# Reordering the two output halves of an LSTM step on TensorE, VectorE and ScalarE

## What was changed

TensorE takes the first output half through all four slices of the state, and then the second. It waits for the second half of the state before the third slice of the first output half. On ScalarE the tanh of the second half's gates comes ahead of the tanh of the first half's cell. On VectorE the RNN's high part goes ahead of the second sum, the second half's gate products and cell go ahead of the first half's state, and `add_y1` goes between the two parts of that state. No arithmetic is added or removed.

```diff
--- before.py
+++ after.py
@@ -206,16 +206,14 @@
             def recurrent0(t, states, weights):
 
                 pe.wait_ge(seed0_done, t + 1)
-                for k_half in range(HALVES):
-                    if t:
-                        pe.wait_ge(h0_ready[k_half], t)
-                    for half in range(HALVES):
-                        cols = slice(half * COLSH, (half + 1) * COLSH)
-                        for k in range(k_half * SUBH, (k_half + 1) * SUBH):
-                            for part in weights:
-                                last = tiles(rec0_ps[t % 2][half][:, 0:COLSH], states[:, k], lambda q: part[:, k, q, cols])
-                        if k_half == HALVES - 1:
-                            last.then_inc(rec0_done[half], 1)
+                for half in range(HALVES):
+                    cols = slice(half * COLSH, (half + 1) * COLSH)
+                    for k in range(SUB):
+                        if t and half == 0 and k % SUBH == 0:
+                            pe.wait_ge(h0_ready[k // SUBH], t)
+                        for part in weights:
+                            last = tiles(rec0_ps[t % 2][half][:, 0:COLSH], states[:, k], lambda q: part[:, k, q, cols])
+                    last.then_inc(rec0_done[half], 1)
 
             def input1(r, half):
 
@@ -436,18 +434,22 @@
                     turn0(0, t)
                     add0(0, n)
                     turn0(1, t)
+                if rnn_state:
+                    state1_high(s - 1)
+                if lstm:
+                    add0(1, n)
                     gate_products(0, n)
-                    add0(1, n)
                     cell(0, n)
                 if rnn_state:
-                    state1_high(s - 1)
-                    add_y1(s - 1)
                     state1_low(s - 1)
                 if lstm:
+                    gate_products(1, n)
+                    cell(1, n)
                     state_high(0, n)
-                    gate_products(1, n)
+                if rnn_state:
+                    add_y1(s - 1)
+                if lstm:
                     state_low(0, n)
-                    cell(1, n)
                     state_high(1, n)
                     state_low(1, n)
                 if rnn:
@@ -494,6 +496,21 @@
                     act.wait_ge(turned1_done, s)
                 own = (mask_scaled[1] if s else mask)[:, s % PAIR:s % PAIR + 1]
                 nc.scalar.activation(rec1_ps, in1_ps[s // PAIR % 2], ACT.Copy, scale=own).then_inc(seed1_done, 1)
+
+            def gates(half, t):
+                act.wait_ge(pre0_done[half], t + 1)
+                nc.scalar.activation(gates_cell[:, half, 0:GATES].rearrange("p g n -> p (g n)"), pre0[half],
+                                     ACT.Tanh, scale=unscale[0][:, :] if t else 0.5).then_inc(gates_done[half], 1)
+
+            def o_half(half, t):
+                act.wait_ge(gates_done[half], t + 1)
+                nc.scalar.activation(o_scaled[:, half], gates_cell[:, half, 2], ACT.Copy, bias=H_SCALE / 2,
+                                     scale=H_SCALE / 2).then_inc(o_scaled_done[half], 1)
+
+            def tanh_cell(half, t):
+                act.wait_ge(cell_done[half], t + 1)
+                nc.scalar.activation(tanh_c[half], gates_cell[:, half, GATES], ACT.Tanh,
+                                     scale=0.5).then_inc(tanh_c_done[half], 1)
 
             act.wait_ge(b0_in, 16)
             double(g_columns(b0_sb[:, :].rearrange("p (q c) -> p q c", q=1))).then_inc(b0_doubled, 1)
@@ -540,17 +557,12 @@
                     act.wait_ge(seed1_done, s + 1)
                     bias1(s // 2 + 2)
                 if t < STEPS:
-                    for half in range(HALVES):
-                        act.wait_ge(pre0_done[half], t + 1)
-                        nc.scalar.activation(gates_cell[:, half, 0:GATES].rearrange("p g n -> p (g n)"), pre0[half],
-                                             ACT.Tanh, scale=unscale[0][:, :] if t else 0.5).then_inc(gates_done[half], 1)
-
-                        act.wait_ge(gates_done[half], t + 1)
-                        nc.scalar.activation(o_scaled[:, half], gates_cell[:, half, 2], ACT.Copy, bias=H_SCALE / 2,
-                                             scale=H_SCALE / 2).then_inc(o_scaled_done[half], 1)
-                        act.wait_ge(cell_done[half], t + 1)
-                        nc.scalar.activation(tanh_c[half], gates_cell[:, half, GATES], ACT.Tanh,
-                                             scale=0.5).then_inc(tanh_c_done[half], 1)
+                    gates(0, t)
+                    o_half(0, t)
+                    gates(1, t)
+                    tanh_cell(0, t)
+                    o_half(1, t)
+                    tanh_cell(1, t)
 
 
 def kernel(x, cond_1024, L0_cond_Wx, L0_cond_Wh, L0_cond_b, L1_cond_Wx, L1_cond_Wh, L1_cond_b):
```

## The computation

```python
# LSTM, per step t; a has 4 * 512 columns
a = x[:, t] @ Wx0 + b0 + h @ Wh0
i, f, o, g = sigmoid(a_i), sigmoid(a_f), sigmoid(a_o), tanh(a_g)
c = f * c + i * g
h = o * tanh(c)
y0[:, t] = x[:, t] + h
# RNN, per step t
h1 = tanh(h1 @ Wh1 + y0[:, t] @ Wx1 + b1)
y[:, t] = y0[:, t] + h1
```

## Baseline

| what | value |
|---|---|
| median of three runs | 2323.71 us |
| lowest, highest | 2322.61, 2323.74 us |
| profiled execution: time, span | 2324.58, 2322.7 us |
| TensorE matmul busy | 2276.7 us (98%) |
| TensorE weight load busy | 1545.2 us (67%) |
| VectorE busy | 1894.1 us (82%) |
| ScalarE busy | 1664.3 us (72%) |
| mean granted TensorE clock | 0.99 |
| share of the chain that ended last | TensorE 95%, VectorE 2%, ScalarE 1% |

### One profiled run, no edit

How to read it: one execution, slowest core, us unless ns; L and a number is a source line. 1 busy time by engine, 2 the same in 40 slices (tenths; PEclk the granted TensorE clock), 3 DMA queues, 4 the chain that set the end, 5 groups by cost and what they waited for, 6 DMA issues and landing times.

```text
span 2322.7 us, 150617 instructions
## 1 busy us (share of the span) xinstructions
PE 2276.7 (98%) x65564; PEld 1545.2 (67%) x65564; DVE 1894.1 (82%) x10283; ACT 1664.3 (72%) x5662; POOL 1.8 (0%) x10
## 2 busy tenths in 40 slices
PE   5999999999999999999999999999999999999997
PEld 2666666666666666666666666666666666666665
DVE  5888888888888888888888888888888888888886
ACT  4777777777777777777777777777777777777775
POOL 0000000000000000000000000000000000000000
PEclk7999999999999999999999999999999999999999
DMA  5000000000000000000000000000000000000000
GB/s 206 8 20 20 23 18 22 13 18 22 23 18 14 22 18 22 22 18 13 18 23 22 18 22 14 18 22 22 18 13 22 18 22 18 22 14 18 22 14 12
DMA packets 16738, 54.03 MB, mean 23 GB/s; under 512 B 2256, under 2 KB 2384, under 8 KB 14800
## 3 DMA queue, kind: packets, MB, share of 16 engines
q1 hardware_dynamic: 16080, 44.41, 5.4%
HBM read 27.62 MB, written 16.78 MB: 19 GB/s over the span
## 4 chain that ended last, share of the span: by engine, by line
PE 95%; DVE 2%; ACT 1%; issue 1%; POOL 0%; DVEq 0%; ACTq 0%; POOLq 0%
PE rec_ps L178 39%; PE in_ps L178 37%; PE rnn_ps L178 19%; ACT wh_part L476 1%; DVE largest_slice L279 0%; DVE turned L355 0%; DVE uv L367 0%; ACT gates_cell L545 0%; DVE h_parts L383 0%; DVE gate_ps L361 0%; DVE h_parts L391 0%; DVE pre_sb L361 0%; DVE gates_cell L372 0%; DVE h_full L384 0%; ACT tanh_c_sb L552 0%
## 5 line engine op out<-in xcount | busy, mean ns | idle before, releaser
L178 PE MATMUL rec_ps<-wh_part,h_parts 128*32 128x256 f16 x32704 | 1011.1, 274 | 6.6 <-DVE h_parts L391 5.5
L178 PE MATMUL in_ps<-wx_sb,x_sb 128*32 128x512 f32 x8192 | 972.1, 594 | 22.7 <-ACT wx_sb L464 22.7
L178 PEld LDWEIGHTS rec_ps<-wh_part,h_parts 128*32 128x32 f16 x32704 | 802.2, 96 | 91.6 <-issue 8.4
L355 DVE STREAM_TRANSPOSE turned<-rec_ps 128x256 f32<-128x256 f32 x1024 | 457.0, 446 | 127.4 <-PE rec_ps L178 127.3
L178 PEld LDWEIGHTS in_ps<-wx_sb,x_sb 128*32 128x32 f32 x8192 | 240.7, 110 | 346.2 <-issue 331.3
L178 PEld LDWEIGHTS rnn_ps<-wx_sb,y 128*32 128x32 f32 x8192 | 235.1, 110 | 316.0 <-issue 314.1
L486 ACT ACTIVATE rec_ps<-in_ps,mask_scaled 128x256 f32<-128x256 f32 x1022 | 406.3, 434 | 1.7 <-PE in_ps L178 1.3
L178 PE MATMUL rnn_ps<-wh_part,h_parts 128*32 128x128 f16 x16352 | 318.1, 220 | 8.6 <-DVE h_parts L419 8.6
L178 PE MATMUL rnn_ps<-wx_sb,y 128*32 128x128 f32 x8192 | 313.1, 273 | 1.8 <-ACT rnn_ps L496 1.6
L545 ACT ACTIVATE gates_cell<-gate_ps,unscale 128x128 f32<-128x128 f32 x511 | 187.9, 368 | 152.6 <-DVE gate_ps L361 120.6
L178 PEld LDWEIGHTS rnn_ps<-wh_part,h_parts 128*32 128x32 f16 x16352 | 281.2, 97 | 11.2 <-ACT rnn_ps L496 5.7
(11 more groups left out here) (52 smaller groups left out, 1403.7 us busy)
## 6 DMA issues: line engine op xcount, KB each, us to landing
x_sb<-xT SPq DMA_DIRECT2D x32, 512.0 KB, 3.8
yT<-y SPq DMA_DIRECT2D x64, 256.0 KB, 2.0
wh_sb<-wh SPq DMA_DIRECT2D x5, 1024.0 KB, 9.3
wx_sb<-wx SPq DMA_DIRECT2D x5, 1024.0 KB, 17.6
b_sb<-b SPq DMA_DIRECT2D x1, 256.0 KB, 2.8
b_sb<-b SPq DMA_DIRECT2D x1, 64.0 KB, 11.8
h_first<-h0T SPq DMA_DIRECT2D x1, 32.0 KB, 19.4
```

What stands on the lines that cost most here:

```text
L178: last = nc.tensor.matmul(out[QUAD * q:QUAD * (q + 1)], states, weights(q), start=False, stop=True, tile_position=(0, QUAD * q), skip_grou ...
L355: nc.vector.transpose(turned0[:, half].rearrange("p b n -> p (b n)"), rec0_ps[t % 2][half][:, 0:COLSH]).then_inc(turned0_done[half], 1)
```

## On the chip

The kernel now needs 1.5% less time.

The changed kernel takes 2289.32 us, the median of 4 runs (2287.48 to 2289.73), against 2323.22 us for the kernel before beside it: 33.9 us less, a ratio of 0.9854 with a 95% interval of 0.9841 to 0.9866.

A forecast was written before the change was run, and what follows sets the result against it. The prediction took a ring through VectorE and ScalarE to set the 4.40 us step, with TensorE almost the limit. Without the wait TensorE sets it: 0.09 us times 511 saves 46 us, giving 2277 us, range 2260 to 2308.

The forecast's parts named there:

- The wait: On TensorE, half-way through the recurrent piece: waiting for the state's second half loses an estimated 0.09 us a step, and goes.
- The size: Whole kernel: removing TensorE's wait saves 0.09 us a step, times 511 is 46 us.
- The path of the ring: Through VectorE and ScalarE, from the second output half's transpose to the low part: 2.98 us, less 0.28 is 2.70.
- the second gates: On ScalarE: taken directly, where they waited from 1007.31 to 1007.59 behind the first half's cell tanh.
- The first half of the state: On VectorE: goes behind the second's cell, but its chain begins 0.4 us earlier, so it should still be on time.
- way to a slower kernel: First half of the state, queued behind the second gates, late by 0.05 us a step: about 2349 us; chance of slower 0.11.

## Afterwards

### Why the prediction was right, and where it was off

The kernel went from 2323.2 to 2289.3 us, 1.5% faster; 2277 us was forecast, with a range of 2260 to 2308. The main cause is that TensorE no longer waits, half-way through its recurrent LSTM product, for the second half of the state: with that wait alone taken out, the kernel before became 26.5 us faster, where the change gains 33.9.

**The wait, right.** The prediction said that TensorE, busy 98% by the profile, loses some time in each step to this wait. With nothing reordered and only this wait taken out of the kernel before (the first two slices of the state read twice), it took 2295.6 us against 2322.2, and the recurrent piece fell from 1.80 to 1.75 us. With the same wait taken out of the changed kernel it took 2287.4 us, 2 us less than with it: after the change nothing of it is left in the typical step, and TensorE's own work of 4.35 us sets it.

**The size, too large.** The sum was 0.09 us a step, 46 us, because it took 1.71 us for the recurrent piece without a wait. That term was mis-sized: the piece is 1.75 us in both kernels that don't wait, in the old order of matmuls and in the new one. So of the 0.14 us in which no weights were loaded only 0.05 us were lost, 26 us in all. Some 7 us more came from single longer steps, which the prediction did not count: by the matmul records the mean step went from 4.415 to 4.351 us, which is 33 us over 511 steps. About half of that is slack: in steps in which VectorE starts an instruction 0.35 us late in both kernels, the step was 0.35 us longer before and is 0.19 us longer after, since the way through the second half of the state now has 0.16 us to spare. The rest are steps with a late instruction before and none after; what makes them late stays open. That these 7 us bring the result nearer to the forecast is luck; without them it would have been about 2297 us, still inside the range.

The Trainium skill, page "TensorE: Matmul & The Clock Gate", section "Back-to-back issue gap", gives 262 cycles at 2.4 GHz as the isolated gap of a matmul of 256 columns, and says that a stream of loads and matmuls can be off it either way; an estimate from it for the 16 matmuls of one of the four column groups is 16 x 262 / 2.4 GHz = 1.75 us. The trace agrees with the isolated gap: 1.75 us at a granted clock of 1.00, the level of 2.4 GHz. By that estimate the wait would have been 1.80 - 1.75 = 0.05 us a step.

**The path of the ring, wrong.** A ring is a chain of work that leaves one event, goes through the other engines and comes back to the same event one step later; no step can be shorter. The prediction drew it through the second output half's transpose, which could start earlier. That transpose did: it started 0.31 us behind TensorE's recurrent piece before, and 0.05 us after. But with TensorE's new order alone it moved as well, to 0.06 us, and the second half of the state came no sooner after the first transpose: 3.48 us in both. The ring runs through the first output half's transpose, from which the first half's gates, its cell and its cell tanh follow, and behind that tanh ScalarE takes the second gates. In the kernel before, the low part of the second half of the state starts 3.48 us after that transpose, and 0.92 us later TensorE has read that state, finished the first output half and let the next transpose start: 4.40 us. TensorE's new order finishes the first output half 0.44 us earlier and wants the state 0.44 us earlier, so it cannot shorten this ring. Alone it gained nothing: 2322.2 us, a ratio of 1.0003 to the kernel before. That the wrong path did not cost the forecast is luck: the other part of the change shortens the right one.

**What shortened that ring: the queues.** The prediction had the second gates (the tanh of the second output half) freed of their wait behind the first half's cell tanh. That was right: they start 0.04 us after the sum that they need, against 0.28 us before, and the 3.48 us become 3.27. The rest of that way comes out even: the second transpose starts 0.19 us later after the first, and the second sum, which now goes ahead of the first gate products too, ends 0.18 us sooner after it. With ScalarE alone put back to its old order the kernel took 2489.5 us, with VectorE alone put back 2393.6 us. Neither works without the other: ScalarE's old order keeps VectorE waiting for the second gates, VectorE's old order waits for a cell tanh that now comes later.

**The first half of the state.** The prediction's way to a slower kernel was that the first half of the state, queued behind the second gates, comes late; it held that this half would still be on time, and with all of the change it is. The danger is real, and TensorE's new order is what prevents it. In the old order TensorE does 48 of 64 matmuls between the first half of the state and the first finished output half, in the new one 32, and that part of the ring falls from 1.88 to 1.44 us. With VectorE and ScalarE reordered and TensorE not, the kernel took 2371.7 us, 2.2% slower, with a ring of 2.63 + 1.88 = 4.51 us. With all three the ring is 2.82 + 1.44 = 4.26 us, 0.09 us under TensorE's 4.35.

So no part of the change that was run without the rest is worth anything: 0 us for TensorE's order, 50 us lost for the two queues' orders, 167 us lost with all but ScalarE's and 71 us lost with all but VectorE's, and 34 us gained by all. VectorE's or ScalarE's order as the only change was not run.

### What to carry to other kernels

In a recurrence, write down each ring: from one event on an in-order engine, through the queues to the state, and through the consumer back to that event. In the six kernels above the step is the longest ring or the busiest engine's own time. Slack in a ring is worth something beyond that: it takes up single delays, as the 0.16 us did here. Asking for data earlier and delivering it earlier by the same amount leaves a ring as it was, and a reordering that shortens one ring has to be priced on the others too.

A matmul engine that is 98% busy may still wait: here the matmul busy share was 98% before and after, and the gap showed only in the weight loads (67% busy before, 71% after). The Trainium skill, page "Perfetto Trace Analysis", section "Identifying the Most-Contended Engine", calls the matmuls' busy share a bad measure of how close a kernel is to the roofline, and advises the share of peak arithmetic and the weight loads' busy share instead; this trace agrees on the matmuls. It also shows that the loads' share need not go to 100%: the changed kernel without any wait for the second half of the state has 1627.6 us of 2285.4, 71% too.

### What was not expected of the hardware

The way from a finished state to the next transpose is long beside the work in it, but little of it is handing over between engines. By the records of the three kernels that this ring bound (the ends of matmuls are modelled), the 0.92 us are, rounded, 0.19 us for the last subtraction on VectorE, 0.05 until TensorE's first matmul on it, 0.35 from there to the start of the sixteenth, 0.27 for that one to end, and 0.05 until the transpose. So each of the two hand-overs is about 0.05 us, and the last matmul's own 0.27 us, of which 0.11 is a slot in the stream, costs more than both. These medians over 420 steps are the same to 0.01 us in all three, with TensorE in either order.
